# A transformer block: attention values by pairs of heads, sums cleared tile by tile, and a new order in the shared and last parts

## The diff under test

The values product is now done once for a pair of heads and half of the query columns at a time: the columns of both heads stand side by side in one matmul of 512 or 256 columns. A pair takes 18 matmuls where it took 24. The order of output tiles is new (values, tile 0 and values in the first head of a pair; tiles 1, 2 and 3 in the second), the shares are kept for both heads, and the buffer of split outputs has half its former size. The sums are cleared in four pieces with a count for each. In the shared stage the router's weights and the biases are loaded ahead of the rows of the second batch, ScalarE and VectorE make the first splits in another order, the products that place tokens are finished during the last first-layer block, the last shared tile is cut in two, one first-layer block of the last batch precedes the last routed product, and VectorE adds the last tiles in another order.

```diff
+    def cleared(self):
+        for i in range(TB):
+            self.K.nc.gpsimd.memset(self.acc[:, i], 0.0).then_inc(self.acc_used, 1)
...
-        pT = sb("a_pT", [P, 2, NPT], F32R)
+        pT = sb("a_pT", [P, 2, 2, NPT], F32R)
         ws = sb("a_ws", [P, 2, 2, CW], F32R)
         stat = sb("a_stat", [P, 4, TB], F32)
         nmax, rsum, rinv = stat[:, 0], stat[:, 1], stat[:, 2]
-        oT = sb("a_oT", [P, 4, 2, S], F32R)
+        oT = sb("a_oT", [P, 2, 2, S], F32R)
         mh = sb("a_mh", [P, 2, 2, 2, D], F32R)
...
-        ends = [psZ[:, :], psS[:, 2]]
-        rest = [(B * PAIRS - 2, 2), (B * PAIRS - 2, 3)] + [(B * PAIRS - 1, t) for t in range(TB)]
+        HALF_ = [(slice(0, 2 * P), [(0, 0, 2), (1, 0, 1)]), (slice(2 * P, S), [(0, 2, 2), (1, 1, 2), (2, 0, 2), (3, 0, 1)])]
+        ends = [psS[:, 2], psZ[:, :]]
+        rest = [(B * PAIRS - 2, 3)] + [(B * PAIRS - 1, t) for t in range(TB)]
+        two_of = lambda bank: bank.rearrange("p (u n) -> p u n", u=2)
...
+                def o_high(n, half, bank=psY[:, :]):
+                    act.wait_ge(pv, n * 2 + half + 1)
+                    nc.scalar.activation(oT[:, :, 0, HALF_[half][0]], two_of(bank), ACT.Copy).then_inc(o_hi, 1)
...
                         exps(g)
+                        if not u and early:
+                            if early == 1:
+                                A.stored(act)
+                            o_high(n - 1, 0)
                         split_high(*todo[0])
                         shares(g)
                         if not (last and u):
                             q_high(g + 1)
                         for c in todo[1:]:
                             split_high(*c)
-                        if u:
-                            if not early:
-                                A.stored(act)
-                            o_high(g - 1, n, v * 2, early < 2)
-                        elif early:
-                            o_high(g - 1, n - 1, 3 - v * 2, early < 3)
-                        p_high(g)
+                        if not u and early:
+                            o_high(n - 1, 1)
+                        p_high(g, u)
 
...
-                    if t == 0:
-                        dve.wait_ge(N.acc_used, n // PAIRS + 1)
+                    dve.wait_ge(N.acc_used, n // PAIRS * TB + t + 1)
                     dve.wait_ge(ac, n * 4 + t + 1)
                     nc.vector.tensor_tensor(acc[:, t], src, acc[:, t], ALU.add).then_inc(ac, 1)
...
-                        if u:
-                            out = (lambda t: add_out(n - 1, t)) if early else (lambda t: None)
-                        else:
-                            out = (lambda t: add_out(n - 2, 2 + t)) if early > 1 else (lambda t: None)
-                        softmax(g, lambda: out(0))
+                        first = u and early
+                        softmax(g, lambda: add_out(n - 1, 1) if first else None)
+                        if early and not u:
+                            o_low(n - 1, 0)
                         split_low(*todo[0])
                         if not (last and u):
                             q_low(g + 1)
-                        out(1)
+                        if early and not u:
+                            add_out(n - 1, 0)
+                        if first:
+                            add_out(n - 1, 2)
                         for c in todo[1:]:
                             split_low(*c)
-                        if u or early:
-                            o_low(g - 1, v * 2 if u else 3 - v * 2)
-                        p_low(g)
+                        if first and not last:
+                            add_out(n - 1, 3, psY[:, :])
+                        if early and not u:
+                            o_low(n - 1, 1)
+                        p_low(g, u)
                         if norm is not None:
                             N.stats_of(dve, norm, v * 2 + u)
                             if u and v:
@@ -1280,8 +1289,12 @@
 
...
-                def values(g):
-                    pe.wait_ge(landed_c, g // H + 1)
-                    pe.wait_ge(p_lo, g * 3 + 4)
-                    pe.wait_ge(o_lo, g + 1)
-                    n = 0
-                    for j in range(TB):
-                        q0 = j * P
-                        o = OFF[j]
-                        w = S - q0
-                        for cs, ps in ((0, 0), (0, 1), (1, 0)):
-                            m = nc.tensor.matmul(psY[:, q0:S], cv[:, j, cs], pT[:, ps, o:o + w], start=n == 0, stop=n == 11)
-                            n += 1
-                    m.then_inc(pv, 1)
+                def values(n, half, bank=psY[:, :], ahead=0):
+                    pe.wait_ge(landed_c, n // PAIRS + 1)
+                    pe.wait_ge(p_lo, n * 6 + 7)
+                    if half == 0:
+                        pe.wait_ge(ac, n * 4 + TB - ahead)
+                    elif ahead == 0:
+                        pe.wait_ge(o_lo, n * 2 + 2)
+                    parts = [(j, i, k, cs, ps) for j, i, k in HALF_[half][1] for cs, ps in ((0, 0), (0, 1), (1, 0))]
+                    for m, (j, i, k, cs, ps) in enumerate(parts):
+                        o = OFF[j] + i * P
+                        last = nc.tensor.matmul(two_of(bank)[:, :, (2 - k) * P:2 * P], cv[:, j, cs],
+                                                pT[:, :, ps, o:o + k * P], start=m == 0, stop=m == len(parts) - 1)
...
                 def pair(n, v, early, last, *_):
                     for u in range(2):
                         g = n * 2 + u
-                        if u:
-                            out = (lambda t: output(n - 1, 1 - v, t)) if early else (lambda t: None)
-                        else:
-                            out = (lambda t: output(n - 2, v, 2 + t)) if early > 1 else (lambda t: None)
                         scores(g, u)
-                        out(0)
+                        if early:
+                            if u:
+                                output(n - 1, 1 - v, 1)
+                            else:
+                                values(n - 1, 0)
                         if not (last and u):
                             qproj(g + 1, 1 - u, g)
-                        out(1)
-                        if u or early:
-                            values(g - 1)
+                        if early:
+                            if u:
+                                output(n - 1, 1 - v, 2)
+                                if not last:
+                                    output(n - 1, 1 - v, 3, psY[:, :], 1)
+                            else:
+                                output(n - 1, 1 - v, 0)
+                                values(n - 1, 1)
                         if not (last and u):
                             pe.wait_ge(q_lo, g + 2)
...
-                values(B * H - 1)
                 for i, (n, t) in enumerate(rest):
-                    output(n, n % 2, t, ends[i % 2], 1 if i else 0)
+                    output(n, n % 2, t, ends[i % 2], 1)
+                    if i == 0:
+                        values(B * PAIRS - 1, 0, ahead=1)
+                        values(B * PAIRS - 1, 1, psX[:, :], 1)
...
-                rows(1, 1)
                 sp.dma_start(waf[:, :, :], K.ins["L0_ffn_wa"].rearrange("(c p) e -> p c e", p=P)).then_inc(wa_in, 16)
                 sp.dma_start(bst[0:SH], K.ins["L0_ffn_sgb"]).then_inc(wa_in, 16)
                 sp.dma_start(bst[SH:2 * SH], K.ins["L0_ffn_sb1"]).then_inc(wa_in, 16)
+                rows(1, 1)
...
-                act.wait_ge(bias_ok, 1)
                 for m in range(2):
-                    gelu(0, m)
                     h_high(1 + m, 0)
                     h_high(1 + m, 1)
+                    if m == 0:
+                        act.wait_ge(bias_ok, 1)
+                    gelu(0, m)
                     y_high(0, m)
                     h_high(1 + m, 2)
...
-                N.last_stats(0)
-                N.last_stats(1)
                 dve.wait_ge(bias_t, 1)
                 v.tensor_copy(bT[:, :, :], po[:, 0, 0:FC * 2 * SH].rearrange("p (f a) -> p f a", f=FC)).then_inc(bias_ok, 1)
                 dve.wait_ge(bias_ok, 1)
                 h_low(1, 0)
                 h_low(1, 1)
-                N.last_stats(2)
-                N.last_stats(3)
+                for i in range(TB):
+                    N.last_stats(i)
                 times(0, 0)
...
+                tokens()
                 times(1, 3)
                 y_low(1, 3)
-                tokens()
...
+                    else:
+                        update(1, TB - 1)
...
+                def weighted(i):
+
+                    dve.wait_ge(a_ok, i + 1)
+                    v.scalar_tensor_tensor(out=at[:, i % NA], in0=got[i % NG][:, i % (NG // 2) * TOP + 1],
+                                           scalar=wt[:, 1, turns[i]:turns[i] + 1], in1=at[:, i % NA],
+                                           op0=ALU.mult, op1=ALU.add).then_inc(cch, 1)
+                    done[0] += 1
```

(129 more changed lines are left out.)

## The program it belongs to

```python
x = L0_attn_x                                    # 4 x 512 x 512
mod = (silu(c) @ wmod).reshape(4, 6, 1, -1)      # sa, ca, ga, sb, cb, gb; ga and gb kept away from 0
h = layernorm(x) * (1 + ca) + sa
x = x + ga * attention(h)        # 16 heads, causal, low-rank keys and values, 512 tokens in each of 4 batches
h = layernorm(x) * (1 + cb) + sb
x = x + gb * ffn(h)
# attention: attn = softmax(mask(q k^T * scale)); o = attn @ v; o.reshape(b, s, H * VD) @ wo
# ffn: h + shared + routed
#   routed: 16 experts, the 2 best of each token; shared: 2 experts for all tokens
#   expert: (gelu(h @ g + gb) * (h @ w1 + b1)) @ w2 + b2
```

## Where the time went without the edit

| what | value |
|---|---|
| median time | 1407.69 us |
| profiled execution: its time, its span | 1406.21 us, 1404.4 us |
| TensorE busy in the span | 1350.0 us (96%) |
| VectorE, ScalarE, GpSimd busy | 854.5, 670.0, 376.0 us |
| TensorE busy in 140 to 1100 us | 934.35 of 960.00 us |
| granted TensorE clock, mean of the span | 0.989 of full speed |
| values matmuls of the attention (line 1326) | 768 |
| TensorE's waits: for the token rows (line 2289), for VectorE at line 2321, "issue" at line 102 | 1.5, 1.2, 1.1 us |
| TensorE's wait for the last low part of the shares (line 1326) | 1.9 us, once |

### Profiler output for the unedited kernel

How to read it: one execution, slowest core, us unless ns; L and a number is a source line. 1 busy time by engine, 2 the same in 40 slices (tenths; PEclk the granted TensorE clock), 3 DMA queues, 4 the chain that set the end, 5 groups by cost and what they waited for, 6 DMA issues and landing times. The chain is left out here.

```text
span 1404.4 us, 23223 instructions
## 1 busy us (share of the span) xinstructions
PE 1350.0 (96%) x7092; PEld 1136.1 (81%) x7092; DVE 854.5 (61%) x1759; ACT 670.0 (48%) x1551; POOL 376.0 (27%) x334
## 2 busy tenths in 40 slices
PE   6899998999999999999999999998998999999997
PEld 3666787888888888888888888886787888888785
DVE  5786754666666666666776666665666444434577
ACT  3333326666666666666666665663322233323232
POOL 0334453000003073030460030900023233233162
PEclk9999999999999999999999999999999999999999
DMA  9999878966577669696799866692727888887374
GB/s 292 379 384 341 299 285 289 343 204 225 203 259 274 221 231 313 211 329 205 238 348 364 292 199 227 232 384 95 304 99 271 286 307 339 304 337 267 128 243 146
DMA packets 160042, 375.59 MB, mean 267 GB/s; under 512 B 23144, under 2 KB 80556, under 8 KB 147680
## 3 DMA queue, kind: packets, MB, share of 16 engines
q1 hardware_dynamic: 144432, 314.34, 64.0%
q0 software_dynamic: 15536, 60.30, 12.0%
HBM read 245.84 MB, written 128.22 MB: 266 GB/s over the span
## 5 line engine op out<-in xcount | busy, mean ns | idle before, releaser
L1155 ACT ACTIVATE a_pr<-a_pr,a_stat 128x128 f32<-128x128 f32 (+3 forms) x256 | 142.0, 556 | 114.1 <-DVE a_stat L1226 113.8
L1326 PEld LDWEIGHTS a_psY<-a_pT,a_cv 128*128 128x128 f32 x768 | 123.7, 188 | 15.7 <-issue 2.1
L1226 DVE CUSTOM_DVE_ANT_0 a_pr<-a_psS,f_mask 128x128 f32<-128x128 f32 (+3 forms) x256 | 114.7, 486 | 33.1 <-PE a_psS L1314 33.0
L1326 PE MATMUL a_psY<-a_pT,a_cv 128*128 128x512 f32 (+3 forms) x768 | 129.7, 317 | 1.9 <-DVE a_pT L1245 1.9
L1161 ACT ACTIVATE a_pr<-a_pr,a_stat 128x128 f32<-128x128 f32 (+3 forms) x256 | 122.1, 548 | 0.0
L1171 ACT ACTIVATE a_oT<-a_psY 128x512 fp32r<-128x512 f32 x64 | 38.2, 596 | 151.3 <-PE a_psY L1326 151.3
L1256 DVE TENSOR_TENSOR n_acc<-a_psZ,n_acc 128x512 f32<-128x512 f32 x125 | 86.3, 691 | 35.3 <-PE a_psZ L104 32.8
L1240 DVE TENSOR_TENSOR a_oT<-a_psY,a_oT 128x512 fp32r<-128x512 f32 x64 | 44.2, 690 | 102.9 <-ACT a_oT L1171 102.9
L102 PE MATMUL a_psX<-a_hT,a_wqk 128*128 128x512 f32 (+1 forms) x256 | 100.3, 392 | 0.6 <-DVEq L1216 0.6
L103 PE MATMUL a_psX<-a_hT,a_wqk 128*128 128x512 f32 (+1 forms) x256 | 100.4, 392 | 0.0
L104 PE MATMUL a_psX<-a_hT,a_wqk 128*128 128x512 f32 (+1 forms) x256 | 100.1, 391 | 0.0
(11 more groups left out here) (357 smaller groups left out, 3443.8 us busy)
## 6 DMA issues: line engine op xcount, KB each, us to landing
w1s_d<-a_ws SPq DMA_DIRECT2D x72, 512.0 KB, 3.5
a_wqk<-wqk_d SPq DMA_DIRECT2D x64, 512.0 KB, 4.6
a_mh<-mhl_d SPq DMA_DIRECT2D x32, 1024.0 KB, 5.3
s_ring<-w1s_d SPq DMA_DIRECT2D x16, 2048.0 KB, 9.3
w2s_d<-a_ws SPq DMA_DIRECT2D x72, 256.0 KB, 4.0
qpe_d<-p_qs SPq DMA_DIRECT2D x16, 1024.0 KB, 5.2
a_rw<-in_L_ffn_rw SPq DMA_DIRECT2D x128, 128.0 KB, 3.5
a_qpe<-qpe_d SPq DMA_DIRECT2D x64, 256.0 KB, 2.7
```

The lines of the kernel that those rows point to most:

```text
L1155: nc.scalar.activation(pr[i], pr[i], ACT.Exp, bias=nmax[:, i:i + 1], scale=-1.0, accum_out=rsum[:, i:i + 1]).then_inc(ex, 1)
L1226: nc.vector.tensor_tensor_reduce(out=pr[i], in0=score[i][:, 0:w], in1=mask[:, S - w:S], scale=-1.0, scalar=3e38, op0=ALU.add, op1=ALU.min, ...
L1326: m = nc.tensor.matmul(psY[:, q0:S], cv[:, j, cs], pT[:, ps, o:o + w], start=n == 0, stop=n == 11)
```

## On the chip

The edit saved 0.96% of the run time.

The changed kernel takes 1393.65 us, the median of 9 runs (1389.15 to 1402.00), where the kernel before took 1407.08 us (9 runs, 1405.55 to 1411.37). The ratio is 0.9904, with a 95% interval of 0.9885 to 0.9924: 13.4 us less. That is some 4 us less gain than the forecast of 1390 us, and inside its range. The profiled execution took 1393.65 us, and its span is 1391.8 us.

A forecast was written before the change was run, and what follows sets the result against it. TensorE was taken to bound the attention and VectorE the end. Savings of 8 + 1.4 + 2.5 + 2.5 + 3.5 = 18 us gave a forecast of 1390 us, between 1382 and 1399 us.

The forecast's parts named there:

- Values products: Attention: twelve products of 512 and six of 256 columns cost 3.48 us a pair, not 3.72; about 0.25 us saved.
- All of it on the path: Attention: the saving of about 0.25 us a pair over 32 pairs, 8 us, shortens the launch in full.
- the sum: Whole kernel: 8 + 1.4 + 2.5 + 2.5 + 3.5 = 18 us less.
- The shared stage and the waits around the routed steps: Shared stage: 2.4 us split wait mostly goes, with slower products behind it, 2.5 us; waits around routed steps, another 2.5 us.
- three waits: Around the routed steps: waits of 1.5, 1.2 and 1.1 us shrink by 2.5 us together.
- The end: VectorE's last tiles: three operations fill its 3.62 us idle gap and one is dropped; 3 us, perhaps 4, summed as 3.5.
- The rival: Attention: split query or shares 0.4 us late in all 64 heads, 26 us lost, about 1415 us; slower had chance 0.05.

The follow-up runs named there:

- fewer raw rows: The changed kernel with 16 instead of 128 rows of the raw weight blocks loaded in heads 40 to 47; 1394.97 us, ratio 0.9909.

## Afterwards

### Why the time fell by 13.4 us, and by less than forecast

**The main cause.** The largest part comes from the attention, where the narrowest values products, those of 128 columns, are gone: a pair of heads takes 23.07 us where it took 23.32, on the engine that sets the pace there. The rest comes from waits at the start of the shared stage and at the end. In the profiled executions the attention gives 7.6 us, the start of the shared stage up to the first routed product 5.9 us, the end 2.7 us, and the routed steps take 3.5 us back. Of the 5.9 and the 3.5 us, 1.4 us is work that only moved from the one stretch to the other. With the attention part alone the kernel took 1401.85 us, with the rest alone 1399.55 us, beside 1407.71 us before.

**Values products: right, to the size.** The forecast was that six of 24 matmuls a pair go, and with them 0.25 us, because a matmul of 128 columns costs nearly as much as one of 256. A pair went from 23.32 to 23.07 us. When the products were cut in two again, for the same columns in 36 matmuls, a pair took 23.72 us and the stretch of the attention 22.9 us more. The score matmuls of 128 columns start 0.11 to 0.12 us apart, those of 256 columns 0.12, those of 512 columns 0.23. The Trainium skill, page "TensorE: Matmul & The Clock Gate", section "LDWEIGHTS (loading the stationary operand)", gives a weight load's ns as its columns / 1.2, by which 128 columns take an estimated 107 ns; the trace agrees with it as the floor under a row of narrow matmuls, 0.11 us from start to start. The same page's section "Back-to-back issue gap" gives about 131 ns for a sustained matmul of 512 columns; here it is 0.23 us, and the measurement decides.

**"All of it on the path": not all.** 32 pairs were counted at full gain, 8 us, and 1.4 us were added for the output tile that now stands before the last values product, where TensorE had waited 1.9 us. Up to the transposes of the last head but one 5.1 us arrived. The last head and the drain gave another 2.5 us, more than the 1.4 forecast, and the wait of 1.9 us is gone. Three heads that come right behind VectorE's statistics of a batch lost 0.50, 0.17 and 0.36 us against their like; in the first of them the trace has TensorE waiting 0.23 us for the split values, which VectorE now writes at that point. And heads 44 to 46, in which two blocks of expert weights are split beside the attention, gained nothing: they took 40.9 us where they took 39.5 before, and without waits would take 35.0 in either kernel. The 1.4 us between the two are within what moves from run to run (with the attention's part alone 38.0 us, with half of the routed weights 41.4, with the shared stage and end alone 38.7). TensorE waits there for the query's split, ScalarE before it for a raw block, and after the wait the transposes run at half clock. The timeline of the change shows it:

```profile
748.24 1.97 PE L1348 MATMUL a_psT<-ident,a_pr 128*128 128x128 f32 x8 [2.91 <-DVE a_qT L1239]
...
763.04 1.04 PE L1348 MATMUL a_psT<-ident,a_pr 128*128 128x128 f32 x8
```

Eight transposes take 1.97 us behind a wait of 2.91 us, and 1.04 us a head later. The granted clock is 0.50 of full speed between 748.0 and 750.5 us, the lower level of 1.2 GHz, and 1.00 between 763 and 765 us. A shorter head does not shorten a stretch in which something else arrives late. What holds the raw block up stays open: with an eighth of its bytes the longest wait was 4.1 us, as before.

**A wait in the first heads that the sum left out.** The second head of the launch now has no values product to do, and the one wait for the split query there is 2.82 us, where the kernel before waited 0.94 us in the second head and 0.94 us in the third. In the profile of the change this cost little: the first two heads took 22.0 us, and 21.7 in both profiles with the old attention. But in four of the other five profiles with the new attention the transposes behind this wait ran at half clock, and the two heads took 25.1 to 26.5 us. The second transposes of the launch, first in the kernel before, then in the change, then in the change with fewer raw rows:

```profile
238.71 1.10 PE L1335 MATMUL a_psT<-ident,a_pr 128*128 128x128 f32 x8 [0.94 <-DVE a_qT L1235]
```

```profile
236.86 1.09 PE L1348 MATMUL a_psT<-ident,a_pr 128*128 128x128 f32 x8 [2.82 <-DVE a_qT L1239]
```

```profile
240.68 1.97 PE L1348 MATMUL a_psT<-ident,a_pr 128*128 128x128 f32 x8 [2.80 <-DVE a_qT L1239]
```

The change can thus lose up to 4.8 us of its gain here. In how many runs it does is not known.

**The shared stage and the waits around the routed steps: right in sum, not in each part.** 2.5 us were forecast for the start and 2.5 us for three waits, of 1.5, 1.2 and 1.1 us, around the routed steps. The stretch from the first transpose of the shared stage to the first routed product went from 102.5 to 96.6 us, 1.4 us of it by the moved products. The wait of 2.4 us for a split became 0.3, the wait for the token rows 0.9 where it was 1.5, and the matmuls at half clock that had followed these waits before (four at 993 us, six at 1078 us) are gone from this trace, while its first sixteen transposes, at 972 us, ran at half clock. The 1.2 us wait at the last routed product is gone, as its place was given to a first-layer block. The third wait, which the profile calls "issue", is 1.1 us in every profile, before and after. So the three waits gave 1.8 us, and a fourth, which the sum did not have, another 0.9: that in the first routed step, which the moved products fill.

**The end: right.** 3.5 us were forecast from filling VectorE's idle time. From TensorE's last matmul to the end of the span it was 9.7 us and is 6.6; with the shared stage and end alone it is 6.6 as well, with the attention alone 10.0. The one other value with the new end is 7.5 us, with fewer raw rows, where VectorE waited 0.8 us for ScalarE among its weighted sums. A part is given back before it: from the closing products of the last batch to TensorE's last matmul it is 40.0 us where it was 38.2, with two waits for VectorE's splits, 0.8 us together, that the kernel before does not have.

**The term that was missing.** The forecast of 18 us had no loss in the routed steps. They took 245.2 us where they took 241.7. The moved products make 0.5 us of that (1.4 us less the wait of 0.9 that they fill), and 2.8 us is one wait for an expert's weights. With half of the weights loaded it was gone, and the steps took 241.9 us. Each expert's load is issued only when the one before has landed, so a late load is passed on to the next. Why it came late in this trace and not in that of the kernel before was not settled. The attention alone had such a wait too, of 1.7 us, and so had the change with its values products cut in two, 2.4 us; the change with fewer raw rows had none, nor had the shared stage and end alone.

**The rival: did not happen.** The forecast named late query splits in all heads, with a time of 1415 us. Undisturbed heads take 11.16 and 11.91 us to 0.01 us, with no wait before their transposes; the split query was waited for in three places where it had been five.

**What stays open.** The waits for transfers do not explain the rest of the gap in the medians. With half of the routed weights the kernel took 0.9926 of the time before, with fewer raw rows 0.9909, with both 0.9906, none below the 0.9904 of the change. Unedited stretches moved by 2 us and more from run to run, the first heads above all: between 216 and 260 us the granted clock was 0.96 in the profile of the change and 0.84 with fewer raw rows. Only one run of each kernel has a trace, so the spread of 1389 to 1402 us was not attributed run by run.

### To carry to other kernels

Where matmuls stand back to back, price them by the distance from start to start for each width, not by columns. Narrow ones that share a stationary operand are worth putting side by side where the width no longer sets the distance: here two of 128 columns cost 0.22 us and one of 256 costs 0.12, while two of 256 cost hardly more than one of 512 (0.236 and 0.233 us). Then look, stretch by stretch, for what paces the kernel once that engine is faster; a gain per step arrives only in the steps where nothing else arrives late. And fill a waiting engine's idle time with work that it has to do anyway, as at the end of this kernel: with the new order the time from TensorE's last matmul to the end was 6.6 us in five of six profiles (7.5 in the sixth), and 9.7 and 10.0 us with the old one.

### What the runs showed of the hardware

After a wait of nearly the same length TensorE went on at full clock in one run and at half clock in another: eight transposes took 1.09 us behind 2.82 us of waiting (granted clock 1.00), and 1.97 us behind 2.80 us (granted clock 0.50). The slower clock held on into the next head, and the first two heads took 22.0 us in the one run and 26.5 us in the other. A matmul of 128 columns cost 0.11 us from start to start in a row of its like, one of 256 columns 0.12, one of 512 columns 0.23. And a transfer with an eighth of the bytes was waited for as long as the whole one (4.1 us), though the DMA share of the stretch fell from 0.97 to 0.81.
